# Spare multiplications on TensorE ahead of the transposes of seven norms and of two routers' projections

## The chip, the cores and the metric

The kernel runs on one core of a Trainium2 chip, in one launch. The metric is the device time of that core in microseconds (us), as the median of several runs; smaller is better. The core's engines run side by side, each in its own order, and wait for one another by semaphores: TensorE (PE in the profile, its weight loads PEld), VectorE (DVE), ScalarE (ACT), GpSimd (POOL) and SyncE (SP), which issues most transfers.

## The reference, cut to what matters

The input is a picture batch `x` of 4 x 56 x 56 pixels with 64 channels, 12,544 tokens. Four pairs of layers follow one another; each adds to `x` what a mixing function makes of a norm of `x`:

```python
x = x + conv_i(_ln_c(x)); t = t + ffn_i(_ln_t(t))      # i = 0..3

def _ln_c(v, eps=1e-06):
    m = jnp.mean(v, axis=-1, keepdims=True)
    s = jnp.var(v, axis=-1, keepdims=True)
    return (v - m) / jnp.sqrt(s + eps)
```

The eight mixers are, in order: neighbourhood attention, a (time-parallel) LSTM, a convolution with signs, a gated mixture of 8 experts (two per token), window attention, a mixture routed per sample, a dynamic convolution, and a second mixture of 8 experts with GELU (two per token). The two mixtures with routing per token begin with a router: `logits = t @ Wr`, 64 channels by 8 experts, then the two largest logits of each token.

## The kernel before, in words

`x` lies in SBUF for the whole run as `env.X`, 128 partitions x 98 tokens x 64 channels in float32. The eight layers run one after another, and each is a chain of stages. A stage opens its own blocks of instructions, one per engine, and all engines meet at a barrier at the end of a block (`Stage`, `Tools.sems`); so nothing of a stage starts before the last instruction of the stage ahead of it has ended.

`norm_stage` (line 127) is the first stage of seven layers: na, lstm, sign, win, sample, dyn and gelu; the gated layer has a norm of its own (`norm_rows_stage`), which is not changed. In it the 98 token columns are cut into 7 chunks (`NCH`) of 14 (`G2`). VectorE takes the mean of all of X (lines 158, 159), subtracts it chunk by chunk (line 162, which counts up the semaphore `centered`, one per chunk), sums the squares that ScalarE makes (lines 200, 169), and makes the reciprocal of the root (lines 172 to 175; in the gelu layer, `renorm`, six instructions more, lines 178 to 185). Then it multiplies chunk by chunk into one of two buffers `xn` (line 192, semaphore `normed`). TensorE has nothing to do up to here. From here it transposes each chunk by 7 multiplications with the identity (line 228) into one of two PSUM buffers `psT`, and ScalarE copies it to `xT` (line 216, or 213 in the lstm layer). VectorE may write an `xn` buffer again only when the transposes of two chunks before are done (`transposed`), and TensorE a `psT` buffer when its copy is done (`copied`).

`route_stage` (line 1342, gated layer) and `router_stage` (line 1170, gelu layer) begin with loads that SP issues one after another: the router's weights, ranks and small tables, all counted by one semaphore `loaded`. TensorE's first instruction is the wait for all of them:

```python
pe.wait_ge(s["loaded"], ONE + n_loads * 16)
```

Behind it come 49 multiplications of 16 columns each (lines 1426 and 1219) that make the logits, in two parts; VectorE copies each part out of PSUM (lines 1451 and 1241) and goes on with some 25 small instructions in a chain, each of which waits for the one before.

Of the kernel before, what the change touches and what calls it, by code (L numbers as in the profile page):

```python
# [76 lines left out]
ONE = 1  # L77
# [46 lines left out]
                        sp.sem_clear(sem)  # L124


def norm_stage(env, name, eps, xT, renorm=False, std2_all=None, steps=None):

    nc = env.nc
    with Stage(env, name) as st:
# [12 lines left out]
        psT = [st.ps(f"psT{k}", [P, 1024]) for k in range(2)]  # L145
# [72 lines left out]

        @block.tensor
        def _(pe):  # L220
            def chunk(i, k, first):

                pe.wait_ge(s["normed"], ONE + i + 1)
                if not first:

                    pe.wait_ge(s["copied"], ONE + i - 1)
                for g in range(CG):
                    last = nc.tensor.transpose(psT[k][:, g * P:(g + 1) * P], xn[k][:, 2 * g:2 * g + 2, :].rearrange("p a c -> p (a c)"),
                                               env.ident[:, :])
                last.then_inc(s["transposed"], 1)  # L230
            chunks(pe, chunk)
# [938 lines left out]
def router_stage(env, name, w_name, gates_T, b_name=None, std2_all=None, eps_sum=0.0):  # L1170
# [4 lines left out]
    with Stage(env, name) as st:  # L1175
# [17 lines left out]
        with st.block() as block:  # L1193
            @block.sync
            def _(sp):
                sp.wait_ge(s["cleared"], ONE + 1)
                for h in range(2):
                    sp.dma_start(w[h * C:(h + 1) * C, h * NE:(h + 1) * NE], d[w_name]).then_inc(s["loaded"], 16)
                sp.dma_start(rank[:, :], d["rank8"].partition_broadcast(P)).then_inc(s["loaded"], 16)
                if b_name:  # L1200
                    sp.dma_start(br[:, :], d[b_name].partition_broadcast(P)).then_inc(s["loaded"], 16)

            @block.scalar
            def _(act):
                act.wait_ge(s["shifted"], ONE + 1)
                nc.scalar.activation(d2[:, :], d2[:, :], ACT.Exp).then_inc(s["exped"], 1)
                if eps_sum:
                    nc.scalar.activation(e[:, :, :], e[:, :, :], ACT.Exp).then_inc(s["exped"], 1)
                for i in range(NCH):
                    act.wait_ge(s["transposed"], ONE + i + 1)  # L1210
                    nc.scalar.activation(gates_T[:, i * CCOL:(i + 1) * CCOL], psT[i % 2][:, 0:CCOL], ACT.Copy).then_inc(s["copied"], 1)

            @block.tensor
            def _(pe):
                pe.wait_ge(s["loaded"], ONE + n_loads * 16)
                for h, (a, b) in enumerate(parts):
                    for g in range(a, b):
                        c0 = h * 512 + (g - a) * 2 * NE
                        last = nc.tensor.matmul(ps[:, c0:c0 + 2 * NE], env.xT[:, g * P:(g + 1) * P], w[:, :], start=True, stop=True)
                    last.then_inc(s["projected"], 1)  # L1220
                pe.wait_ge(s["gated"], ONE + 1)
                for i in range(NCH):
                    if i > 1:

                        pe.wait_ge(s["copied"], ONE + i - 1)
                    for g in range(i * CG, (i + 1) * CG):
                        c0 = (g - i * CG) * P
                        last = nc.tensor.transpose(psT[i % 2][:, c0:c0 + P], e[:, 2 * g:2 * g + 2, :].rearrange("p a e -> p (a e)"), env.ident[:, :])
                    last.then_inc(s["transposed"], 1)

            @block.gpsimd
            def _(pool):
                nc.gpsimd.memset(w[:, :], 0.0).then_inc(s["cleared"], 1)

            @block.vector
            def _(dve):
                ch = Count(dve, s["chain"])
                tt, ts = nc.vector.tensor_tensor, nc.vector.tensor_scalar
                for h, (a, b) in enumerate(parts):
                    dve.wait_ge(s["projected"], ONE + h + 1)  # L1240
                    nc.vector.tensor_copy(L[:, 2 * a:2 * b, :], ps[:, h * 512:h * 512 + 2 * (b - a) * NE].rearrange("p (g e) -> p g e", e=NE)).then_inc(s["taken"], 1)
                dve.wait_ge(s["taken"], ONE + 2)
                dve.wait_ge(s["loaded"], ONE + n_loads * 16)
                if std2_all is not None:

                    ch.done(tt(L[:, :, :], L[:, :, :], bc(std2_all[:, :], full), ALU.mult))
                if b_name:
                    ch.done(tt(L[:, :, :], L[:, :, :], br[:, :].unsqueeze(1).to_broadcast(full), ALU.add))
                ranks = rank[:, :].unsqueeze(1).to_broadcast(full)

                def first_largest(one, m):

                    ch.done(nc.vector.tensor_reduce(m[:, :], L[:, :, :], AX.X, ALU.max))
                    ch.done(tt(one[:, :, :], L[:, :, :], bc(m[:, :], full), ALU.is_equal))
                    ch.done(tt(one[:, :, :], one[:, :, :], ranks, ALU.mult))
                    ch.done(nc.vector.tensor_reduce(z[:, :], one[:, :, :], AX.X, ALU.max))
                    ch.done(tt(one[:, :, :], one[:, :, :], bc(z[:, :], full), ALU.is_equal))

                first_largest(one1, m1)
                if eps_sum:  # L1260
                    ch.done(tt(e[:, :, :], L[:, :, :], bc(m1[:, :], full), ALU.subtract))
                ch.done(nc.vector.scalar_tensor_tensor(L[:, :, :], one1[:, :, :], -3.0e38, L[:, :, :], ALU.mult, ALU.add))
                first_largest(one2, m2)
                tt(d2[:, :], m2[:, :], m1[:, :], ALU.subtract).then_inc(s["shifted"], 1)
                dve.wait_ge(s["exped"], ONE + (2 if eps_sum else 1))

                ch.done(ts(m1[:, :], d2[:, :], 1.0, None, ALU.add))
                if eps_sum:
                    ch.done(nc.vector.tensor_reduce(z[:, :], e[:, :, :], AX.X, ALU.add))
                    ch.done(nc.vector.scalar_tensor_tensor(m1[:, :], z[:, :], eps_sum, m1[:, :], ALU.mult, ALU.add))  # L1270
                ch.done(nc.vector.reciprocal(m1[:, :], m1[:, :]))
                ch.done(tt(d2[:, :], d2[:, :], m1[:, :], ALU.mult))
                ch.done(tt(one1[:, :, :], one1[:, :, :], bc(m1[:, :], full), ALU.mult))
                ch.done(tt(one2[:, :, :], one2[:, :, :], bc(d2[:, :], full), ALU.mult))
                tt(e[:, :, :], one1[:, :, :], one2[:, :, :], ALU.add).then_inc(s["gated"], 1)
# [66 lines left out]
def route_stage(env, name, w_name, seat, rows, who, spare, sorted_rows, b_name=None, std2_all=None, eps_sum=0.0):  # L1342
# [4 lines left out]
    with Stage(env, name) as st:  # L1347
# [36 lines left out]
        with st.block() as block:  # L1384
# [34 lines left out]

            @block.tensor  # L1420
            def _(pe):
                pe.wait_ge(s["loaded"], ONE + n_loads * 16)
                for h, (a, b) in enumerate(parts):
                    for g in range(a, b):
                        c0 = h * 512 + (g - a) * 2 * NE
                        last = nc.tensor.matmul(ps[:, c0:c0 + 2 * NE], env.xT[:, g * P:(g + 1) * P], w[:, :], start=True, stop=True)
                    last.then_inc(s["projected"], 1)

                pe.wait_ge(s["chosen"], ONE + 1)
                for k in range(NE):  # L1430
                    last = nc.tensor.matmul(psC[:, k:k + 1], both[:, :, k], env.ones[:, 0:1], start=True, stop=True)
                last.then_inc(s["counted"], 1)
                pe.wait_ge(s["tallied"], ONE + 1)
                nc.tensor.matmul(psE[:, 0:NE], env.ones[0:T, 0:1], count[:, :], start=True, stop=True).then_inc(s["summed"], 1)
                pe.wait_ge(s["masked"], ONE + 1)
                pe.wait_ge(s["based"], ONE + 1)
                for h in range(2):
                    t = slice(h * HT, (h + 1) * HT)
                    out = psS[:, h * 512:h * 512 + HT * NE]
                    nc.tensor.matmul(out, before[:, :], both[:, t, :].rearrange("p t e -> p (t e)"), start=True, stop=False)  # L1440
                    nc.tensor.matmul(out, env.ones[0:T, :], ahead[:, t, :].rearrange("p t e -> p (t e)"), start=False, stop=False)
                    last = nc.tensor.matmul(out.rearrange("p (t e) -> p t e", e=NE), env.ones[0:1, :], base[:, :].unsqueeze(1).to_broadcast([1, HT, NE]), start=False, stop=True)
                last.then_inc(s["placed"], 1)
# [1622 lines left out]
```

## Time and profile before

| what | value |
|---|---|
| time, median of 3 runs (lowest to highest) | 4091.39 us (4087.32 to 4092.76) |
| the profiled execution's own time | 4091.33 us |
| its span, first to last instruction | 4089.5 us |
| TensorE busy | 2773.0 us, 68% of the span |
| VectorE busy | 2370.8 us, 58% |
| ScalarE busy | 1355.4 us, 33% |
| mean granted clock of TensorE | 0.84 |

The busy shares are means over stages that have different limits: no engine is busy throughout, and since every stage ends at a barrier, the time is the sum of the stages. What a change in one stage is worth has to be read in that stage. The row PEclk in the second part of the page gives, for 40 equal slices, the share of full speed that TensorE's clock was granted; a table of windows gives the same for any stretch. Only two levels occur: 0.50 (1.2 GHz) and 1.00 (2.4 GHz). The record of the clock has no reading yet for the first layer's norm, so that norm is left out of the windows below.

### The profile page before, as it was taken

The numbers are of one execution on the slowest core, as the hardware profiler recorded it, in microseconds if no ns is written. First come the engines' busy times: TensorE is split into PE (matmuls) and PEld (weight loads), VectorE is DVE, ScalarE is ACT, GpSimd is POOL, SyncE is SP. The second block draws the span as 40 slices with busy tenths as digits, with TensorE's granted clock in tenths as the row PEclk, the third lists the DMA queues.
The fourth block names the chain that finished last, engine by engine and source line by source line (L and its number), as shares of the span: only waits on it lengthen the run. The fifth ranks groups of instructions, "written<-read, shape, count | busy, mean of one in ns | idle before, by whom it ended". The sixth has DMA issues, their size and how long they took to land. (4 is left out here: it accounts for less than half of the span.)

```text
span 4089.5 us, 52893 instructions
## 1 busy us (share of the span) xinstructions
PE 2773.0 (68%) x16778; PEld 1430.1 (35%) x16779; DVE 2370.8 (58%) x2815; ACT 1355.4 (33%) x1844; POOL 572.4 (14%) x767
## 2 busy tenths in 40 slices
PE   3299999999747543004999972888827175498997
PEld 2145445445346422001333321555513134222222
DVE  4699888889455643202666656667663723455554
ACT  2311111111034320002555542555524301277775
POOL 0000000000000013874555541000000010000000
PEclk9599999999879875557999995989968587699998
DMA  4600000000100029001000002000000000100001
GB/s 80 126 3 5 2 4 4 2 5 5 36 3 0 0 77 65 26 26 38 27 28 28 29 22 74 1 0 0 0 8 1 1 10 0 26 0 0 0 0 31
DMA packets 157369, 81.52 MB, mean 20 GB/s; under 512 B 126082, under 2 KB 146996, under 8 KB 156148
## 3 DMA queue, kind: packets, MB, share of 16 engines
q1 hardware_dynamic: 143860, 66.70, 8.7%
q0 software_dynamic: 13440, 13.99, 1.1%
q8 instruction: 33, 0.54, 0.1%
q14 instruction: 36, 0.29, 0.0%
HBM read 45.80 MB, written 34.84 MB: 20 GB/s over the span
## 5 line engine op out<-in xcount | busy, mean ns | idle before, releaser
L887 PE MATMUL na_psO<-xT,ident 128*128 128x448 f32 x1470 | 608.0, 570 | 64.6 <-DVE xT L697 64.6
L1899 DVE SCALAR_TENSOR_TENSOR gated_hid<-gated_psL,gated_undo,gated_sl 128x512 f32<-128x512 f32 x280 | 209.9, 750 | 411.4 <-ACT gated_sl L1857 405.7
L887 PEld LDWEIGHTS na_psO<-xT,ident 128*128 128x128 f32 x1470 | 292.8, 201 | 357.7 <-issue 264.5
L2893 DVE TENSOR_TENSOR gelu_hid<-gelu_gate,gelu_act 128x896 f32<-128x896 f32 x224 | 244.0, 1092 | 223.9 <-PE gelu_psY L2803 120.5
L693 DVE TENSOR_TENSOR xT<-na_sc,na_v 128x2800 f32<-128x2800 f32 x105 | 322.5, 3072 | 45.9 <-PE na_psO L887 36.0
L2861 ACT ACTIVATE gelu_act<-gelu_psU,gelu_b,gelu_undo 128x896 f32<-128x896 f32 x224 | 245.1, 1097 | 104.9 <-PE gelu_psU L2820 104.8
L1857 ACT ACTIVATE gated_sl<-gated_psU,gated_undo 128x512 f32<-128x512 f32 x280 | 192.4, 687 | 237.4 <-PE gated_psL L1781 237.4
L1731 POOL DMA_INDIRECT gated_y_rows<-gated_yr,gated_to x224 | 215.7, 963 | 214.8 <-DVE gated_yr L1889 161.7
L815 ACT ACTIVATE na_sc<-na_psS 128x392 f32<-128x392 f32 x105 | 52.1, 497 | 576.8 <-PE na_psS L875 576.7
L1781 PE MATMUL gated_psU<-gated_xs,gated_w 128*128 128x512 f16 x672 | 203.1, 384 | 34.3 <-DVE gated_hid L1899 33.4
L1529 POOL DMA_INDIRECT gated_sorted_x<-gated_in_rows,gated_in_seat x196 | 208.1, 1062 | 117.4 <-issue 62.2
L2803 PE MATMUL gelu_psY<-gelu_hid,gelu_w 128*64 128x448 f32 x896 | 216.3, 564 | 4.6 <-DVE gelu_hid L2893 4.6
L2820 PE MATMUL gelu_psU<-gelu_xs,gelu_w 128*128 128x448 f16 x896 | 218.1, 370 | 1.1 <-ACT gelu_act L2861 1.0
L1769 PE MATMUL gated_psX<-gated_ident,gated_xr 128*128 128x128 f16 x224 | 21.9, 221 | 243.8 <-DMA gated_xr<-gated_sorted_x 243.8
L1794 PE MATMUL gated_psY<-gated_hid,gated_wd 128*64 128x512 f32 x672 | 180.8, 617 | 0.0
L693 DVE TENSOR_TENSOR na_prod<-na_q,na_k 128x1400 f32 (+1 forms) x105 | 169.6, 1615 | 3.7 <-DVE na_pair L723 1.6
L1781 PE MATMUL gated_psL<-gated_xs,gated_w 128*128 128x512 f16 x560 | 167.1, 380 | 0.0
L875 PE MATMUL na_psS<-na_pair,ident 128*128 128x392 f32 x420 | 159.1, 502 | 0.0
L1015 POOL MEMSET na_out_w<- 128x128 f32 x1 | 0.2, 204 | 1047.7 <-POOLq L96 1047.7
L2820 PEld LDWEIGHTS gelu_psU<-gelu_xs,gelu_w 128*128 128x128 f16 x896 | 74.0, 101 | 199.0 <-issue 82.5
L1841 ACT ACTIVATE gated_xs<-gated_psX 128x512 f16<-128x512 f16 x56 | 33.0, 588 | 314.6 <-PE gated_psX L1769 314.6
L1781 PEld LDWEIGHTS gated_psU<-gated_xs,gated_w 128*128 x672 | 49.7, 97 | 198.8 <-issue 197.8
(512 smaller groups left out, 4762.6 us busy)
## 6 DMA issues: line engine op xcount, KB each, us to landing
gated_sorted_x<-gated_in_blank SPq DMA_DIRECT2D x1, 7392.0 KB, 24.7
gated_xr<-gated_sorted_x SPq DMA_DIRECT2D x56, 132.0 KB, 2.1
gated_out_y<-gated_y_rows SPq DMA_DIRECT2D x14, 448.0 KB, 5.4
gated_y_rows<-gated_yr,gated_to POOLq DMA_INDIRECT x224, 2.1
na_rows_o<-na_turned SPq DMA_DIRECT2D x60, 56.0 KB
na_rows_v<-na_qkv_rows SPq DMA_DIRECT2D x14, 224.0 KB, 3.2
xT<-na_rows_v SPq DMA_DIRECT2D x8, 392.0 KB, 15.6
gated_sorted_x<-gated_in_rows,gated_in_seat POOLq DMA_INDIRECT x196, 2.2
```

The costliest lines, as they stand in the source:

```text
L693: nc.vector.tensor_tensor(main, near(slice(E, E + MID), [P, K, n, MID]), slide(far[:, row, :, :]), ALU.mult).then_inc(sem, 1)
L887: last = nc.tensor.matmul(psO[parity][:, 0:HD * W], env.ident[:, :], ring[b][:, l].rearrange("p c j -> p (c j)"), start=(kr == 0 and l == ...
L1529: nc.gpsimd.indirect_dma_start(out=sorted_rows[:, :], out_offset=bass.IndirectOffsetOnAxis(ap=seat[k][:, t:t + 1], axis=0), in_=rows[k][:, ...
L1731: nc.gpsimd.indirect_dma_start(out=y_rows[:, :], out_offset=bass.IndirectOffsetOnAxis(ap=to[k][:, q:q + 1], axis=0), in_=yr[k][:, q, :], i ...
L1781: last = nc.tensor.matmul(ps[:, :], w13[p][:, bass.ds(e, 1), c0:c0 + P].rearrange("p a n -> p (a n)"), xs[k][:, :], start=(p == 0), stop=( ...
L1794: last = nc.tensor.matmul(psY[k][(j % 2) * C:(j % 2 + 1) * C, :], wd[k][:, j * C:(j + 1) * C], hid[k][j][:, :], start=(r == 0), stop=(r == 2))
L1857: nc.scalar.activation(sl[j % 2][:, :], psU[j % 2][:, :], ACT.Silu, scale=undo1[:, :]).then_inc(s["silu"], 1)
L1899: nc.vector.scalar_tensor_tensor(hid[k][j][:, :], psL[j % 2][:, :], undo3[:, :], sl[j % 2][:, :], ALU.mult, ALU.mult).then_inc(s["prod"], 1)
L2803: last = nc.tensor.matmul(psY[h * C:(h + 1) * C, 0:TC], w2[:, e, j, :], hid[k % 2][:, h, :], start=False, stop=(k % NS == NS - 1))
L2820: last = nc.tensor.matmul(psU[k % 2][:, bank(h)], w1[p][:, e, j * HT:(j + 1) * HT], xs[h][:, cols(t)], start=(p == 0), stop=(p == 1))
L2861: nc.scalar.activation(act_out[k % 2][:, :, :], both(psU[k % 2]), ACT.Gelu, bias=b1[:, e, j:j + 1], scale=undo[:, :]).then_inc(s["gelu"], 1)
L2893: nc.vector.tensor_tensor(hid[k % 2][:, :, :], gate[(t * NE + e) % 2][:, :, :], act_out[k % 2][:, :, :], ALU.mult).then_inc(s["prod"], 1)
```

## The change

A new helper multiplies the identity with 512 columns of `X`, in float32, n times. In `norm_stage` TensorE now waits for the fifth of the seven centered chunks and then makes 11 such multiplications into the upper half of `psT[1]`, ahead of its transposes. In the two routers it makes 5 of them, into the first half of `ps`, ahead of the wait for the loads. What they write is overwritten by the transposes and projections that follow, and nothing reads it. No other engine's instructions change.

```diff
+def keep_busy(nc, env, ps, n):
+
+    for _ in range(n):
+        nc.tensor.matmul(ps, env.ident[:, :], env.X[:, 0:8, :].rearrange("p t c -> p (t c)"), start=True, stop=True)
...
 def norm_stage(env, name, eps, xT, renorm=False, std2_all=None, steps=None):
...
         @block.tensor
         def _(pe):
+            pe.wait_ge(s["centered"], ONE + 5)
+            keep_busy(nc, env, psT[1][:, 512:1024], 11)
+
             def chunk(i, k, first):
...
             @block.tensor
             def _(pe):
+                keep_busy(nc, env, ps[:, 0:512], 5)
                 pe.wait_ge(s["loaded"], ONE + n_loads * 16)
```

The last piece stands twice, in `router_stage` and in `route_stage`.

TensorE's instructions at the start of the sign layer's norm, before:

```order
L117 UNCONDITIONAL_BRANCH
L219 UNCONDITIONAL_BRANCH
L228 MATMUL sign_norm_psT<-ident,sign_norm_xn 128x128 x7
L151 UNCONDITIONAL_BRANCH
L151 ISA
```

and after the change (line numbers are larger by 6 or more):

```order
L117 UNCONDITIONAL_BRANCH
L225 UNCONDITIONAL_BRANCH
L130 MATMUL sign_norm_psT<-X,ident 128x512 x11
L237 MATMUL sign_norm_psT<-ident,sign_norm_xn 128x128 x7
L157 UNCONDITIONAL_BRANCH
L157 ISA
```

Eleven multiplications (L130) now stand ahead of the first chunk's seven transposes, in the block's own code and not in its loop; the same holds in the other six norms.

TensorE's instructions at the start of the gated layer's router, before:

```order
L117 UNCONDITIONAL_BRANCH
L1420 UNCONDITIONAL_BRANCH
L1426 MATMUL gated_router_ps<-gated_router_w,xT 128x16 x49
L1431 MATMUL gated_router_psC<-ones,gated_router_both 98x1 x8
L1434 MATMUL gated_router_psE<-gated_router_count,ones 1x8
```

and after the change:

```order
L117 UNCONDITIONAL_BRANCH
L1430 UNCONDITIONAL_BRANCH
L130 MATMUL gated_router_ps<-X,ident 128x512 x5
L1437 MATMUL gated_router_ps<-gated_router_w,xT 128x16 x49
L1442 MATMUL gated_router_psC<-ones,gated_router_both 98x1 x8
L1445 MATMUL gated_router_psE<-gated_router_count,ones 1x8
```

Five multiplications stand ahead of the 49 projections, and the wait for the loads has moved from the block's start to behind them.

## Rows read from the trace of the kernel before

**Rows 1.** The page: span, TensorE's busy time, its granted clock in 40 slices.

```profile
span 4089.5 us, 52893 instructions
...
PEclk9599999999879875557999995989968587699998
```

**Rows 2.** Windows (length, busy time and count by engine, PEclk, DMA): six norms, first transpose to last copy.

```profile
core 0: us, PE busy (x) PEld busy (x) DVE busy (x) ACT busy (x) POOL busy (x), PEclk, DMA share, GB/s
...
1174.13:1184.09 9.96, 8.01 (x49) 6.59 (x49) 6.28 (x6) 6.42 (x7) 0.00 (x0) 0.86 0.00 0
1420.71:1431.44 10.73, 8.93 (x49) 7.54 (x49) 6.40 (x6) 6.42 (x7) 0.00 (x0) 0.75 0.00 0
2509.50:2520.23 10.73, 8.96 (x49) 7.58 (x49) 6.40 (x6) 6.43 (x7) 0.00 (x0) 0.74 0.00 0
3027.40:3037.43 10.03, 8.07 (x49) 6.60 (x49) 6.23 (x6) 6.45 (x7) 0.00 (x0) 0.85 0.00 0
3256.79:3267.51 10.72, 9.07 (x49) 7.68 (x49) 6.41 (x6) 6.42 (x7) 0.00 (x0) 0.73 0.00 0
3442.24:3452.88 10.64, 8.58 (x49) 7.19 (x49) 6.31 (x6) 6.33 (x7) 0.00 (x0) 0.78 0.00 1
```

**Rows 3.** Timeline (start, length, engine, line, idle before and releaser): the sign layer's norm.

```profile
1404.10 7.10 DVE L162 TENSOR_TENSOR sign_norm_xc<-X,sign_norm_mean  x7 [0.36 <-DVE sign_norm_mean L159]
...
1419.56 2.09 DVE L192 TENSOR_TENSOR sign_norm_xn<-sign_norm_xc,sign_norm_rstd 128x896 f32<-128x896 f32 x2
...
1420.71 6.00 PE L228 MATMUL sign_norm_psT<-ident,sign_norm_xn 128*128 128x128 f32 x28 [26.50 <-DVE sign_norm_xn L192]
...
1429.40 0.98 PE L228 MATMUL sign_norm_psT<-ident,sign_norm_xn 128*128 128x128 f32 x7 [0.31 <-DVE sign_norm_xn L192]
1430.52 0.92 ACT L216 ACTIVATE xT<-sign_norm_psT 128x896 f32 x1 [0.37 <-PE sign_norm_psT L228]
```

**Rows 4.** Timeline of PE alone: the lstm layer's norm once the clock is up.

```profile
1178.65 2.00 PE L228 MATMUL lstm_norm_psT<-ident,lstm_norm_xn 128*128 128x128 f32 x14 [0.38 <-DVE lstm_norm_xn L192]
1181.04 2.00 PE L228 MATMUL lstm_norm_psT<-ident,lstm_norm_xn 128*128 128x128 f32 x14 [0.39 <-DVE lstm_norm_xn L192]
```

**Rows 5.** Timeline of PE alone: float32 multiplications of 448 columns at full clock.

```profile
207.41 5.42 PE L887 MATMUL na_psO<-xT,ident 128*128 128x448 f32 x14
212.67 0.49 PE L872 MATMUL na_psS<-na_table,na_ident 128*128 128x392 f16 x2
```

**Rows 6.** Timeline: the na and the gelu layer's norms, centered chunks and first transposes.

```profile
27.42 7.10 DVE L162 TENSOR_TENSOR na_norm_xc<-X,na_norm_mean  x7 [0.37 <-DVE na_norm_mean L159]
...
48.27 1.97 PE L228 MATMUL na_norm_psT<-ident,na_norm_xn 128*128 128x128 f32 x8 [48.27 <-DVE na_norm_xn L192]
...
3423.14 7.10 DVE L162 TENSOR_TENSOR gelu_norm_xc<-X,gelu_norm_mean  x7 [0.35 <-DVE gelu_norm_mean L159]
...
3442.24 5.64 PE L228 MATMUL gelu_norm_psT<-ident,gelu_norm_xn 128*128 128x128 f32 x28 [30.09 <-DVE gelu_norm_xn L192]
```

**Rows 7.** Windows of 20 us from the first transpose: lstm, sign, gelu.

```profile
1174.13:1194.13 20.00, 8.01 (x49) 6.59 (x49) 6.28 (x6) 6.42 (x7) 0.94 (x6) 0.76 0.03 5
1420.71:1440.71 20.00, 8.93 (x49) 7.54 (x49) 6.40 (x6) 6.42 (x7) 6.70 (x2) 0.67 0.08 15
3442.24:3462.24 20.00, 11.46 (x63) 10.07 (x63) 6.31 (x6) 7.61 (x8) 0.11 (x1) 0.67 0.01 1
```

**Rows 8.** Windows: the gated router, then the gelu router, each loads first and projections next.

```profile
1542.50:1547.60 5.10, 0.00 (x1) 0.01 (x1) 0.00 (x0) 1.28 (x1) 5.08 (x2) 0.50 0.25 42
1547.60:1568.70 21.10, 21.09 (x98) 20.98 (x98) 0.69 (x1) 0.00 (x0) 5.62 (x1) 0.50 1.47 15
...
3454.80:3459.36 4.56, 0.00 (x1) 0.00 (x1) 0.00 (x0) 1.28 (x1) 0.11 (x1) 0.50 0.05 3
3459.36:3480.45 21.09, 21.09 (x98) 20.98 (x98) 0.69 (x1) 0.00 (x0) 0.00 (x0) 0.50 0.00 1
```

**Rows 9.** Groups of instructions by line (count, busy, mean ns, idle before): the gated router, VectorE.

```profile
L1451 DVE COPY gated_router_L<-gated_router_ps 128x512 f32<-128x512 f32 x1 | 0.7, 692 | 26.8 <-PE gated_router_ps L1426 26.8
```

More of the change, by code:

```diff
@@ L1421, in _ @@
             def _(pe):
+                keep_busy(nc, env, ps[:, 0:512], 5)
                 pe.wait_ge(s["loaded"], ONE + n_loads * 16)
```

## The prediction

> **What bounds the kernel now.** I read the page first, for the clock [rows 1]: TensorE is granted full speed in most of the run, with dips where layers meet. The reader is to see that the change can act only there: it adds work to an engine that was idle, so all it can give is a higher clock for what follows. I then laid a window over each norm, from its first transpose to the end of its last copy [rows 2]. Each takes 9.96 to 10.73 us, the same 49 transposes and 7 copies, and the short ones are those with the higher clock. Since there are two levels only, the share tells how long the clock stayed low: (1 - 0.86) x 2 x 9.96 = 2.8 us in lstm, and likewise 5.4 in sign, 5.6 in win, 3.0 in sample, 5.8 in dyn and 4.7 in gelu. I call this the rise time; it is counted from the start of dense work, and its mean is 4.55 us. The timeline of one norm shows why it costs [rows 3]: TensorE idles 26.5 us while VectorE works, starts on the first normed chunk at 1420.71, needs 6.00 us for the first 28 transposes and at the end, with the clock up, 0.98 us for 7. VectorE then waits for transposes, not the other way round. Every stage ends at a barrier, so what a norm loses the kernel loses.
>
> In the routers [rows 8] TensorE idles 5.1 us (gated) and 4.56 us (gelu) until the loads land, then runs 98 instructions in 21.1 us: 49 multiplications, two instructions for each in float32, 0.215 us apiece. The clock is 0.50 throughout, although TensorE is busy without a break: this work, 16 columns at a time, does not raise it. VectorE waits 26.8 us for it [rows 9] and everything after hangs on VectorE.
>
> **The cost of one spare multiplication.** The nearest row is the same operation, identity times float32, with 448 columns at full clock [rows 5]: 14 instructions from 207.41 to 212.67, 0.376 us each. For 512 columns that is 0.430 us, at half clock 0.86 us, and there are two instructions per multiplication. So 11 are 22 instructions: 9.46 us at full clock, 18.9 us at half. With a rise time T the stretch is 9.46 + T/2, for T from 2.8 to 5.8: 10.9 to 12.4 us. Five are 10 instructions: 4.3 + T/2, 5.7 to 7.2 us, 6.6 at the mean.
>
> **The norms, full clock.** A norm in which the clock is up from the first transpose goes at the pace of [rows 4]: two chunks in 1181.04 - 1178.65 = 2.39 us, set by transposes of 0.98 us, VectorE's multiplication (2.09 us for two [rows 3]) and the hand-overs of a double buffer. The seventh chunk starts 3 x 2.39 = 7.2 us after the first, then come 0.98 us of transposes, 0.14 us of hand-over and a copy of 0.92 us: 9.2 us in all. Against [rows 2] that gives 0.76 (lstm), 1.53 (sign), 1.53 (win), 0.83 (sample) and 1.52 us (dyn), 6.2 together.
>
> **The norms, room.** The spare work starts at the fifth of seven centered chunks: in sign at 1404.10 + 5/7 x 7.10 = 1409.2, and the first transpose at 1420.71 leaves 11.5 us [rows 3]; lstm, win, sample and dyn have the same. A stretch of 10.9 to 12.4 us thus ends up to 0.6 us early or 0.9 us late. Lateness is paid in full, since the first chunk holds up VectorE's third. With the six rise times it is 0, 0.7, 0.75, 0, 0.85 and 0.3, on average 0.4 us. So the five give 6.2 - 5 x 0.4 = **4.2 us**. In gelu the room is 14.0 us, from 3428.2 to 3442.24 [rows 6], and TensorE is idle again for 1.6 to 3.1 us before its first transpose. The trace gives the two ends for that: in gelu's norm the clock fell 1.9 us after the last transpose [rows 7] (raised time (0.67 - 0.50) x 2 x 20 = 6.8 us from the rise at 4.7, transposes ended at 9.6), in lstm's 10.4 us after the rise, 4.3 us after its transposes. I take half of gelu's 1.44 us: **0.7**. In na the room is 15.7 us, from 32.5 to 48.27 [rows 6], and the idle time 3.3 to 4.8 us; the clock will mostly be down again. I take **0**; the ends are 0 and 1.5.
>
> **The rule that speaks against it.** In sign the clock rose 5.4 us into a stretch in which TensorE had done nothing but transposes, and before it idled 26.5 us [rows 2, 3]. The Trainium skill (TensorE: Matmul & The Clock Gate, Part 4: PE-mode transpose) says that full clock does not engage for transpose-mode, which does not count as busy in the same way. By the row the transposes keep the clock that the spare work raised; by the rule they would lose it, which is the fourth case below. The trace does not bear the rule out.
>
> **The routers.** The spare work starts with the block and ends 6.6 us later, 1.5 us after gated's loads and 2.1 us after gelu's; that delay is paid, since the projections stand behind it. What does it buy? No row shows 16-column work at full clock; the bounds are no gain and twice the speed. I take twice, because the transposes, also loads of 128 float32 weights with little behind them, go from 6.00 us for 28 to 0.98 us for 7. How long does the clock stay up, if the projections don't hold it? It stayed at least 6.8 us after the rises of [rows 7]. The spare work uses 4.3 - T/2 of that, 2.0 us at the mean, so 4.8 us are left, in which 9.6 us of half-clock work is done. Net: 4.8 - 1.5 = **3.3 us** in gated and 4.8 - 2.1 = **2.7 us** in gelu. (T cancels: a late rise delays the projections and leaves as much more of the raised clock.)
>
> Nothing else is queued behind the new waits: TensorE alone waits for `centered`, and VectorE, which counts it up, never waits for the spare work. In gated, GpSimd's copy and SP's transfers run beside it and end before VectorE's chain does.
>
> **Sum.** 4.2 + 0.7 + 0 + 3.3 + 2.7 = 10.9 us off the profiled execution's 4091.33, which is 0.06 us under the median: **4080.4 us**.
>
> **Rivals.**
> 1. As above: 4080.4, within about 4 us either way, by where the rises fall. 0.60.
> 2. The clock falls soon after the spare work ends in the routers, 1.9 us as after gelu's transposes: that saves 1.9 in each, 3.8 us against 3.6 of delay, 0.2 in place of 6.0: 4086.2. For it: 16 columns did not raise the clock. Against: the 6.8 us. 0.17.
> 3. The clock, once up, holds through the projections: 21.1/2 = 10.5 us less, each minus its delay, 9.0 + 8.4 = 17.4 in place of 6.0: 4069. For it: falls in the rows follow idle time. 0.06.
> 4. Transposes do not hold the clock: it falls 1.9 to 4.3 us after the spare work, so some four of seven chunks run at half clock and end where they did before, minus the lateness: norms -2.0, routers 6.0, 4087. This is what the skill's sentence would do here. 0.05.
> 5. Slower: the clock rises too late under the spare work, and TensorE reaches its transposes late. The place is the 11.5 us room. A norm loses once the lateness passes its 1.2 us of mean gain, at a rise time of 2 x (11.5 + 1.2 - 9.46) = 6.5 us. Were there no rise at all, five norms would lose 7.4 us each, na 3.2, gelu 4.9, the routers 3.5 and 4.1: 53 us, 4144. Against: the longest rise time seen is 5.8 us, and 448 columns of the same operation run at full clock. 0.05.
> 6. It does nothing that counts, because gains and lateness cancel: 4091. The order of instructions shows the multiplications in place, so they are made; only their worth is open. 0.07.
>
> **Numbers.** Within 0.2% (8.2 us), the least that a measurement of this kernel can tell from no change, lie all of 4 and nearly all of 2 and 6, and the upper end of 1. Faster: 0.9 of case 1, case 3 and a little of 2, 0.64. Slower: case 5 and a trace of 6, 0.06. The rest is 0.30. The range 4074 to 4088 holds cases 1, 2 and 4 with their spread and leaves out 3, 5 and 6, under 2 in 10.
>
> **What would show it.** Windows over the norms should read 1.00 for the clock and 9.2 to 10.2 us in lstm, sign, win, sample and dyn, with the first transpose up to 0.9 us behind VectorE's chunk; na should look as before. The routers' projections should start 0.6 to 2.7 us after the loads and take 16 to 17 us, with a fall of the clock inside. The forecast is wrong if the projections stay at 0.50 from their first instruction, if the clock falls among the transposes, or if the spare stretch passes 12.7 us.

## The result, and the profile after

The changed kernel takes 4080.20 us, the median of 8 runs (4072.34 to 4085.88); beside it the kernel before took 4088.88 us (8 runs, 4084.61 to 4092.76). The ratio is 0.9974 with a 95% interval of 0.9963 to 0.9985, so the change gains 0.26%, 10.6 us of 4089, and between 6 and 15 by the interval (the medians alone differ by 8.7). The profiled execution took 4085.88 us, the longest of its kernel's eight runs, with a span of 4084.1 us against [rows 1]: 5.4 us less, half of what the ratio shows. Where the other half went in that one execution is part of what follows.

The windows over the same six norms, and na's ahead of them, in the trace of the changed kernel (first transpose to the end of the last copy):

```profile
core 0: us, PE busy (x) PEld busy (x) DVE busy (x) ACT busy (x) POOL busy (x), PEclk, DMA share, GB/s
48.18:58.16 9.98, 8.05 (x49) 6.58 (x49) 6.23 (x6) 6.43 (x7) 0.00 (x0) 0.85 0.00 0
1178.08:1187.21 9.13, 6.77 (x50) 5.17 (x48) 6.04 (x6) 6.43 (x7) 0.00 (x0) 1.00 0.00 0
1424.02:1433.19 9.17, 6.85 (x50) 5.21 (x49) 6.36 (x6) 6.43 (x7) 0.00 (x0) 1.00 0.00 0
2509.32:2518.45 9.13, 6.80 (x50) 5.16 (x48) 6.09 (x6) 6.43 (x7) 0.00 (x0) 1.00 0.00 0
3028.28:3037.46 9.18, 6.85 (x50) 5.22 (x49) 6.38 (x6) 6.44 (x7) 0.00 (x0) 1.00 0.00 0
3257.19:3266.39 9.20, 6.87 (x50) 5.24 (x49) 6.38 (x6) 6.43 (x7) 0.00 (x0) 1.00 0.00 0
3441.95:3451.13 9.18, 6.85 (x49) 5.22 (x49) 6.39 (x6) 6.43 (x7) 0.00 (x0) 1.00 0.00 1
```

Against [rows 2] the PEclk column now reads 1.00 from the first transpose to the last copy in six norms, and their lengths are 9.13 to 9.20 us instead of 9.96 to 10.73. ScalarE's copies did not get faster: its busy time is 6.43 us, against 6.33 to 6.45 before. In na the clock was low for (1 - 0.85) x 2 x 9.98 = 3.0 us. TensorE had been idle ahead of the transposes in na and in gelu, as the brackets of its timeline tell (na first):

```profile
48.18 1.12 PE L237 MATMUL na_norm_psT<-ident,na_norm_xn 128*128 128x128 f32 x4 [3.53 <-DVE na_norm_xn L198]
3441.95 0.98 PE L237 MATMUL gelu_norm_psT<-ident,gelu_norm_xn 128*128 128x128 f32 x7 [1.41 <-DVE gelu_norm_xn L198]
```

The timeline of TensorE in sign's norm, which answers to [rows 3]:

```profile
1412.56 11.62 PE L130 MATMUL sign_norm_psT<-X,ident 128*128 128x512 f32 x22 [15.04 <-DVE sign_norm_xc L168]
1424.02 2.05 PE L237 MATMUL sign_norm_psT<-ident,sign_norm_xn 128*128 128x128 f32 x14
1426.40 2.06 PE L237 MATMUL sign_norm_psT<-ident,sign_norm_xn 128*128 128x128 f32 x14 [0.33 <-DVE sign_norm_xn L198]
```

The 22 spare instructions take 11.62 us and end as the first chunk is ready; 14 transposes need 2.05 us from the start.

The windows over the two routers in the changed kernel, cut where the clock changes, the gated one first (spare work at half clock, then full clock, then half clock again; in gelu's four lines the spare work begins with 1.06 us at the clock that was still up from the norm):

```profile
1543.73:1549.60 5.87, 5.87 (x7) 2.49 (x8) 0.00 (x0) 1.24 (x1) 5.87 (x2) 0.50 0.26 51
1549.60:1556.40 6.80, 6.80 (x54) 5.98 (x52) 0.00 (x0) 0.00 (x0) 4.78 (x1) 1.00 0.97 25
1556.40:1567.00 10.60, 10.60 (x51) 10.49 (x50) 0.69 (x1) 0.00 (x0) 0.00 (x0) 0.50 1.90 5
3453.10:3454.16 1.06, 1.06 (x3) 0.58 (x4) 0.00 (x0) 1.06 (x1) 0.07 (x1) 1.00 0.00 0
3454.16:3457.60 3.44, 3.44 (x6) 1.40 (x5) 0.00 (x0) 0.19 (x1) 0.00 (x0) 0.51 0.08 8
3457.60:3464.40 6.80, 6.80 (x52) 5.82 (x51) 0.00 (x0) 0.00 (x0) 0.00 (x0) 1.00 0.00 0
3464.40:3475.30 10.90, 10.87 (x52) 10.76 (x51) 0.69 (x1) 0.00 (x0) 0.00 (x0) 0.50 0.00 0
```

The clock rises under the spare work, stays up over some half of the projections and falls among them. The gated router's spare work and projections, from TensorE's timeline:

```profile
1543.72 7.43 PE L130 MATMUL gated_router_ps<-X,ident 128*128 128x512 f32 x10 [6.10 <-PEq L96]
1550.99 16.01 PE L1437 MATMUL gated_router_ps<-gated_router_w,xT 128*128 128x16 f32 x98
```

The projections start 7.3 us after the block began (1543.69) instead of 5.07, and take 16.01 us instead of 21.1 [rows 8]. They end 23.31 us after the block's start in gated (26.16 before) and 22.21 in gelu (25.64 before).

For the table below I read three things in each trace: for the seven norms, the time from the end of the first normed chunk to the end of the last copy, summed; for the two routers, the time from the block's start to the end of the projections, summed; and two long loops in which TensorE is the busiest engine and whose code no kernel here touches: the neighbourhood attention, from its first score multiplication to the first transpose behind the loop, and the window attention, from its first multiplication to the first transpose of its add. All in us.

| kernel | norms | routers | neighbourhood loop | window loop | span |
|---|---|---|---|---|---|
| before | 73.93 | 51.80 | 969.41 | 456.60 | 4089.5 |
| the change | 65.70 | 45.52 | 974.15 | 459.75 | 4084.1 |
| norms_only | 66.86 | 52.52 | 971.33 | 462.23 | 4088.6 |
| routers_only | 73.63 | 46.63 | 971.92 | 457.35 | 4085.0 |
| norms_narrow | 74.47 | 51.84 | 972.72 | 461.31 | 4095.7 |
| norms_16 | 89.39 | 45.39 | 973.31 | 456.62 | 4101.7 |
| routers_10 | 66.99 | 55.79 | 971.27 | 457.52 | 4092.9 |
| sized | 66.31 | 46.75 | 972.94 | 456.54 | 4078.9 |
| same_1 | 74.46 | 52.04 | 968.58 | 457.18 | 4089.1 |
| same_2 | 73.79 | 51.78 | 965.96 | 456.34 | 4082.6 |
| same_3 | 73.76 | 51.82 | 972.19 | 460.00 | 4091.3 |

In the changed kernel the norms gave 8.2 us and the routers 6.3, 14.5 together; the two loops were 4.7 and 3.2 us longer in that execution. The first two columns are where the change acts; whether the next two belong to it is asked at the end of the experiments.

### The profile page after: what moved, and what is told of

Read it like the earlier page. It is cut to its first block and busy times, and to the rows that moved or that the text cites. A ratio compares the mean times of both kernels' runs of the same rounds, so it can differ in the third digit from the quotient of the medians.

```text
span 4084.1 us, 53241 instructions
## 1 busy us (share of the span) xinstructions
PE 2858.8 (70%) x16952; PEld 1451.2 (36%) x16953; DVE 2370.4 (58%) x2815; ACT 1356.7 (33%) x1844; POOL 573.3 (14%) x767
```

## The experiments

**The two parts, each alone.** In `norms_only` both routers lose their five spare multiplications:

```diff
-                keep_busy(nc, env, ps[:, 0:512], 5)
```

> Spare multiplications in the seven norms alone, none in the routers. Theory (the clock, up when the transposes begin): the seven norms end 9.2 to 9.4 us after their first normed chunk (na about 10), as in the trace of the change, 8.2 us less together; the routers' projections end 26.2 and 25.6 us after their block begins, as before; in all about 8 us less than before, ratio 0.998. Rival (the gain is the routers'; the norms end no sooner or pay it back behind them): norms 10.0 to 10.8 us or the stage behind longer by as much, ratio 1.000.

It ran at a ratio of 0.9986 (0.9977 to 0.9995) to the kernel before. The norms gained 7.1 us, the routers nothing. The expected 8.2 us was missed by 1.1, nearly all of it in one norm: lstm's took 10.34 us (na's 10.14 is the expected "about 10"). TensorE's timeline of lstm's shows why, and the windows under it give the clock over the spare work:

```profile
1162.04 12.77 PE L130 MATMUL lstm_norm_psT<-X,ident 128*128 128x512 f32 x22 [16.80 <-DVE lstm_norm_xc L168]
1174.65 1.69 PE L237 MATMUL lstm_norm_psT<-ident,lstm_norm_xn 128*128 128x128 f32 x14
...
1181.74 0.98 PE L237 MATMUL lstm_norm_psT<-ident,lstm_norm_xn 128*128 128x128 f32 x7 [0.39 <-DVE lstm_norm_xn L198]
```

```profile
1162.04:1168.23 6.19, 6.19 (x8) 2.58 (x9) 6.19 (x7) 4.17 (x5) 0.00 (x0) 0.50 0.00 1
1168.23:1174.65 6.42, 6.42 (x17) 2.78 (x15) 5.78 (x7) 0.29 (x1) 0.00 (x0) 1.00 0.00 0
```

Here the clock rose 6.2 us into the spare work, which then took 12.77 us, where in sign's norm of the changed kernel it took 11.62. The first normed chunk was ready at 1173.44 and the first transpose started 1.21 us after it, where 0.05 is the usual hand-over: it was 1.16 us late. The norm ended 10.34 us after that chunk, where sign's in the changed kernel took 9.24. The lateness is paid.

In `routers_only` the norms lose theirs:

```diff
-            pe.wait_ge(s["centered"], ONE + 5)
-            keep_busy(nc, env, psT[1][:, 512:1024], 11)
```

> Five spare multiplications in the two routers alone, none in the norms. Theory: projections end about 23.3 and 22.5 us after the block begins (before: 26.2 and 25.6), 6 us less together, ratio 0.9985; the norms 10.0 to 10.8 us as before. Rival (the delay of 2.2 and 1.6 us eats what the clock gives): projections end at 25.5 us or later, ratio 1.000.

The ratio is 0.9983 (0.9974 to 0.9992). The projections ended 23.32 us (gated) and 23.31 us (gelu) after the block's start, 5.2 us less together where 6 was expected, and the norms stayed at 10.0 to 10.8. Gelu's router missed the expected 22.5 and gained 1.1 us less than in the change itself (22.21), where the clock was still up from the norm for the first 1.06 us of the spare work, as its first window shows; here it was down when that work began. Both intervals lie below 1, so each part gains by itself. The two ratios come to 5.7 and 7.0 us and the whole to 10.6, which agree within their intervals.

**Is a busy engine enough?** `norms_narrow` puts 26 multiplications of 16 columns in place of the 11 of 512, and none in the routers.

```diff
+def keep_narrow(nc, env, ps, n):
+
+    for _ in range(n):
+        nc.tensor.matmul(ps[:, 0:16], env.ident[:, :], env.X[:, 0, 0:16], start=True, stop=True)
...
-            keep_busy(nc, env, psT[1][:, 512:1024], 11)
+            keep_narrow(nc, env, psT[1][:, 512:1024], 26)
```

> In each norm 26 multiplications of 16 columns in place of 11 of 512 (52 instructions of 0.213 us: 11.1 us of a TensorE that is busy without a break), none in the routers. Theory (the clock asks for columns that stream, not for a busy engine): it stays at 0.50 under them, the norms end 10.0 to 10.8 us after the first normed chunk as before, ratio 1.000. Rival (any unbroken work raises it): 9.2 to 9.4 us, about 8 us less, ratio 0.998.

The ratio is 0.9999 (0.9987 to 1.0011). Its windows over sign's and win's norm, each the narrow work first and then the transposes and copies:

```profile
1411.26:1422.71 11.45, 11.27 (x52) 11.17 (x53) 11.03 (x13) 4.46 (x6) 0.00 (x0) 0.50 0.00 0
1422.71:1432.67 9.96, 7.98 (x49) 6.57 (x49) 6.34 (x6) 6.43 (x7) 0.00 (x0) 0.86 0.00 0
2500.45:2511.89 11.44, 11.27 (x52) 11.16 (x53) 11.02 (x13) 4.45 (x6) 0.00 (x0) 0.50 0.01 1
2511.89:2522.62 10.73, 9.14 (x49) 7.76 (x49) 6.40 (x6) 6.42 (x7) 0.00 (x0) 0.73 0.00 0
```

TensorE was busy 11.27 of 11.45 us, by the profile's count as busy as under the wide work, and the clock stayed at 0.50; the transposes behind it began at half clock and the norms took what they took before. The rival, that any unbroken work raises the clock, is out. Which property of the 512-column work does it, this run does not separate: its 16-column multiplications are also weight loads almost throughout (PEld 11.17 us), where the wide work of lstm's norm above has 5.36 us of them in 12.61. The projections in the routers, 16 columns wide as well, do not raise the clock either [rows 8], and it falls while they run.

**Is lateness paid in full?** `norms_16` has 16 in place of 11 in each norm.

```diff
-            keep_busy(nc, env, psT[1][:, 512:1024], 11)
+            keep_busy(nc, env, psT[1][:, 512:1024], 16)
```

> 16 spare multiplications instead of 11 in each norm (routers as in the change). Theory (lateness is paid in full): 32 instructions are 13.8 us at full clock plus half the rise time, 15.2 to 16.7 us against room of 11.5, so the first transposes of lstm, sign, win, sample and dyn come 3.7 to 5.2 us late and these norms end 12.9 to 14.4 us after the first normed chunk instead of 9.3; gelu (room 14.0) is 1.2 to 2.7 late, na (room 15.7) 0 to 1. In all about 23 us more than the change, some 13 us more than before, ratio to before 1.002 to 1.004. Rival (the double buffers and VectorE's chain hide the lateness, the transposes catch up): norms about 10 us, ratio 0.997 to 0.998.

Lstm's, sign's, win's, sample's and dyn's norms began their transposes 3.96 to 5.10 us late and took 13.15 to 14.29 us; gelu's was 2.47 late, na's not at all, and took 9.25. In sum the norms took 23.7 us more than with 11, as expected. In sign's norm:

```profile
1415.75 16.72 PE L130 MATMUL sign_norm_psT<-X,ident 128*128 128x512 f32 x32 [15.04 <-DVE sign_norm_xc L168]
1432.30 1.69 PE L237 MATMUL sign_norm_psT<-ident,sign_norm_xn 128*128 128x128 f32 x14
```

and, from the timeline of all engines there, VectorE's next multiplications:

```profile
1433.41 2.09 DVE L198 TENSOR_TENSOR sign_norm_xn<-sign_norm_xc,sign_norm_rstd 128x896 f32 x2 [5.26 <-PE sign_norm_psT L237]
```

VectorE idles 5.26 us before its third chunk, whose buffer the late transposes hold: the double buffer hides nothing of it. The rival is out. The whole kernel, however, moved less than its norms: the ratio to before is 1.0010 (0.9999 to 1.0021) where 1.002 to 1.004 was expected. By the ratios that is about 15 us more than the change. The difference of the two ratios is known to about 6 us either way, so 23.7 lies outside it. The norms' 23.7 us are in the trace; why the timed runs show some 9 us less stays open.

**What ends the raised clock in the routers?** `routers_10` doubles the routers' spare work.

```diff
-                keep_busy(nc, env, ps[:, 0:512], 5)
+                keep_busy(nc, env, ps[:, 0:512], 10)
```

> 10 spare multiplications instead of 5 in the two routers (norms as in the change). They take 8.6 us plus half the rise time, 10.0 to 11.5 us, so the projections start 5 to 6.5 us after the loads. Theory A (the raised clock lasts some 6.8 us from its rise, whatever runs): it falls about as the spare work ends, little of the projections runs at full clock, they end 30 to 32 us after the block begins (before: 26.2 and 25.6; the change: 23.3 and 22.2). Theory B (it lasts some 5 us from the last wide multiplication, as in the traces of the change): they end at 26 to 27.5 us. Against the change A is about 16 us slower in all, B about 8.

The projections ended 28.39 us (gated) and 27.40 us (gelu) after the block's start: gelu's within B's 26 to 27.5 us, gated's between the two theories and nearer to B. The ratio to before is 1.0006 (0.9996 to 1.0015), by the ratios some 13 us more than the change, which is known too roughly to choose between 8 and 16. The gated router's windows, cut where the clock changes and where the spare work ends:

```profile
1541.80:1547.60 5.80, 5.79 (x7) 2.50 (x8) 0.00 (x0) 1.25 (x1) 5.80 (x2) 0.50 0.24 48
1547.60:1553.40 5.80, 5.80 (x16) 2.56 (x14) 0.00 (x0) 0.00 (x0) 4.86 (x1) 1.00 0.76 32
1553.40:1557.80 4.40, 4.40 (x42) 4.40 (x41) 0.00 (x0) 0.00 (x0) 0.00 (x0) 1.00 1.75 5
1557.80:1570.20 12.40, 12.36 (x59) 12.25 (x58) 0.69 (x2) 0.00 (x0) 0.00 (x0) 0.50 1.80 6
```

The raised stretch is 10.2 us here, not 6.8, and it ends 4.4 us after the wide work did. Theory A, on which my sum for the routers rests, is out: the raised stretch has no fixed length. Over the routers of all the kernels with spare work there the clock fell 2.7 to 5.4 us after the wide work ended. The third line also prices the projections at full clock: 42 in 4.40 us (those at both edges counted), about 0.11 us each, half of the 0.215 before.

**Sizes by the room.** `sized` gives na's norm 15, gelu's 13 and the routers 4.

```diff
-    norm_stage(env, "na_norm", 1e-6, env.xT)
+    norm_stage(env, "na_norm", 1e-6, env.xT, spare=15)
...
-                keep_busy(nc, env, ps[:, 0:512], 5)
+                keep_busy(nc, env, ps[:, 0:512], 4)
```

> Sizes by the room: 15 spare multiplications in na's norm, 13 in gelu's, 11 in the other five, 4 in the routers. Theory: na's norm ends 9.2 to 9.7 us after its first normed chunk instead of 10.0 to 10.8, since TensorE no longer idles 3 us ahead of it; gelu's stays at 9.2 to 9.6; the routers' projections start 0.9 us earlier than with 5, at 6.4 us on average, and end at 21.7 to 25.1 us after the block begins, on average 0.4 us earlier than with 5. In all 0.5 to 2 us less than the change, ratio to before 0.997. Rival (with 4 the clock rises too late to last): projections end at 25 us or later in both routers, ratio 0.998.

The ratio to before is 0.9969 (0.9958 to 0.9980), median 4078.45 us. It cannot be told from the change's 0.9974. na's norm took 9.46 us and gelu's 9.24, as expected: with TensorE at work until the chunk was ready, na's clock stayed up. The routers missed the expected gain of 0.4 us each: they ended at 24.78 and 21.97 us, gated 1.5 us later and gelu 0.2 earlier than with 5, together 1.2 us later. Gated's windows, spare work to the rise, full clock, and the rest:

```profile
1541.40:1547.28 5.88, 5.86 (x7) 2.51 (x8) 0.00 (x0) 1.26 (x1) 5.88 (x2) 0.50 0.20 37
1547.28:1550.68 3.40, 3.40 (x29) 3.04 (x27) 0.00 (x0) 0.00 (x0) 3.40 (x1) 1.00 0.44 64
1550.68:1566.20 15.52, 15.48 (x74) 15.37 (x73) 0.70 (x2) 0.00 (x0) 1.39 (x1) 0.50 1.65 7
```

With 4 the wide work ended 0.7 us after the rise, and the clock fell 3.4 us after the rise; with 5 it stayed up for 6.8.

**Do the loops get slower by the change?** Three more profiles of the kernel before, unchanged.

> The kernel before, unchanged, profiled again. In the trace of the change the loops of the neighbourhood attention and the window attention, whose code is the same, took 974.15 and 459.75 us against 969.41 and 456.60 before. Theory (where the clock's falls lie in these loops differs from one execution to the next): this profile's loops lie anywhere from 969 to 974.5 and from 456.5 to 462.5 us. Rival (the change makes them slower): 969.4 and 456.6 us again, within 0.5.

> The kernel before, unchanged, once more: as for the first repeat. Theory: the two loops from 969 to 974.5 and from 456.5 to 462.5 us. Rival: 969.4 and 456.6 us again, within 0.5.

> The kernel before, unchanged, a third time: as for the first repeat. Theory: the two loops from 969 to 974.5 and from 456.5 to 462.5 us. Rival: 969.4 and 456.6 us again, within 0.5.

The neighbourhood loop took 968.58, 965.96 and 972.19 us, the window loop 457.18, 456.34 and 460.00. Three of these six lie below the expected ranges, by up to 3.0 us. But one and the same code differs by 6.2 and 3.7 us from one execution to the next, and the rival, that the kernel before always takes 969.4 and 456.6, is out. The windows of the two loops in the second and third repeat:

```profile
148.44:1114.40 965.96, 870.30 (x2550) 456.92 (x2550) 792.43 (x896) 143.32 (x138) 0.20 (x1) 0.94 0.04 9
2530.22:2986.56 456.34, 359.41 (x7297) 240.74 (x7297) 300.52 (x243) 229.12 (x373) 20.77 (x61) 0.89 0.00 0
```

```profile
147.42:1119.61 972.19, 877.28 (x2551) 460.08 (x2551) 792.62 (x896) 143.24 (x138) 0.20 (x1) 0.93 0.04 10
2535.15:2995.15 460.00, 362.73 (x7297) 242.59 (x7297) 300.53 (x243) 229.01 (x373) 20.89 (x61) 0.89 0.00 0
```

The longer neighbourhood loop has the lower clock, and TensorE's 7.0 us more of busy time account for the 6.2 us; VectorE's busy time is the same. One question is left. In the four profiles of before this loop averages 969.0 us, in the seven of the edited kernels 972.5, and none of the seven lies under 971.2. Such a shift of 3.5 us would account for the gap between the 14.5 us that the stages gave and the 10.6 of the ratio. But `routers_only`, which changes nothing ahead of that loop, has 971.92 as well; the repeats ran on another chip than the six variants; and the seven profiled executions of edited kernels lie 1.5 to 9.0 us above the medians of their kernels, so their loops are those of slower executions. The timed runs speak against a steady shift. Take for each of the seven its change in time by the ratio, less the change of its norms and routers in the table: this is 3.9, 0.6, -1.5, -1.0, -5.0, 5.4 and 0.0 us in the table's order, each known to 4 or 5 us, and 0.3 in the mean. The 3.9 of the change and the -5.0 of `norms_16` lie in a scatter about nothing. The clock is not all of this scatter: in the trace of `routers_10` the gated layer's loop over its experts took 540.25 us, from TensorE's first transpose in it to its last product, and in the other ten traces 534.4 to 536.3, some at a lower clock; what held it stays open.

## Why the prediction came out as it did

- **One spare multiplication, 0.43 us per instruction.** As forecast: they start 0.43 us apart at full clock and 0.85 at half. The 9.46 us plus half the rise time came to 11.62 us in sign (a rise at 3.9 us: 11.4) and 12.77 in lstm of `norms_only` (6.2 us: 12.6).
- **A norm at full clock, 9.2 us.** 9.13 to 9.20 in six norms.
- **Lateness in the five norms, 0.4 us each: mis-sized.** It was 0.19, 0.01, 0.14, 0.01 and 0 in the profile of the change, and the five gave 6.0 us instead of 4.2. Over the four kernels with 11 in these norms (20 norms) it averages 0.22 us and reaches 1.17, more than the 0.9 that I allowed. I had taken the rise times of the transposes, mean 4.55 us; under the spare work of these 20 norms they were 4.1 us in the mean, with stragglers up to 6.2.
- **gelu 0.7 us, na 0.** Both too low. gelu gave 1.46: TensorE's 1.4 us of idle time there left the clock up. na gave 0.75, though the clock was down again 0.5 us ahead of its first transpose, as forecast; it came back after 3.0 us, where before, as the 10.73 us of that norm tell, it took 5.4 to 5.8, which is luck: na gave 0.64 in `norms_only` and 0.14 in `routers_10`. That 15 spare multiplications make it 9.46 us shows that the idle time was the reason.
- **The routers, 3.3 and 2.7 us.** 2.85 and 3.43. The sum held, but the step under it failed as a rule: I let the clock stay up 6.8 us from its rise. That was so with 5 (6.80 us in both); with 10 it was 10.2 us and with 4, in gated, 3.4. And 1.1 us of gelu's 3.43 came from the norm's clock, still up when the spare work began, for which the forecast had no term; in `routers_only`, without it, gelu gave 2.33.
- **Transposes hold the clock.** They did, in six norms, over 9.1 to 9.2 us after the last wide multiplication. The Trainium skill (TensorE: Matmul & The Clock Gate, Part 4: PE-mode transpose) has full clock not engaging for transpose-mode; the trace of this kernel's transposes does not agree, with 1.00 in these windows, and the measurement decides.
- **The sum, 10.9 us.** The ratio gives 10.6 (6 to 15), but that the number agrees so closely is luck: the stages that the change touches gave 14.5 in the profile, 3.6 more than forecast (1.8 in the five norms, 0.8 in gelu's and 0.75 in na's, 0.3 in the routers), and the difference is within what untouched loops vary by.
- **The rivals.** The second (a fall soon after the spare work) and the third (no fall) are answered by the fall 5.2 and 5.1 us after it, the fourth (transposes lose the clock) by the 1.00 in six norms, the sixth (nothing that counts) by an interval that ends at 0.9985. The fifth, slower, needed a mean rise time of 6.5 us; the latest rise seen was 6.2. `norms_16` shows it to be a real danger all the same: with five multiplications too many the whole gain is gone (1.0010, 0.9999 to 1.0021).

## What to carry to other kernels

While TensorE has nothing to do, its clock can be raised for the work that follows, as here. In these norms multiplications of 512 columns raised it 2.9 to 6.2 us after they began, and multiplications of 16 columns, at the same busy share, did not. The spare work has to reach up to the moment the engine is needed: an idle gap of 3.0 to 4.5 us in na's norm lost the raised clock again, one of 1.4 us in gelu's did not. Work out the length from both clock levels and the room, since every microsecond past it was paid in full. Read the effect stage by stage: a gain of 0.26% was plain in windows over the touched stages, while the spans of four single executions of the kernel before differed by nearly as much, 8.7 us or 0.21%.

## What the runs showed that I had not expected

The same loop of the same kernel took 965.96 to 972.19 us in four profiles, at a mean clock of 0.94 and 0.93; with the window loop's 456.34 to 460.00 that is more than the 8.7 us between the repeats' spans of 4082.6 and 4091.3. And the clock, once raised, can fall after 3.4 us: it did in `sized`, where the wide work ended 0.7 us after the rise.
